# First layer of a four-layer kernel: batches taken in couples, both normalisations in one ScalarE instruction per tile, bias as a bf16 product

## The diff under test

The loop over batches is replaced by code written out for eight couples of batches, eight tiles each. ScalarE normalises x into XL, and y into the same tiles of XL, with one instruction per tile (scale and offset together); GpSimd works out the offset as minus the mean times the inverse root. The bias is one product of three bf16 rows that add up to the fp32 bias, in place of an fp32 product; the rows are prepared on VectorE. x is loaded in eight pieces, the first of them ahead of the constants, of which the identity comes alone and the rest last. The scan reads the one column of A as a broadcast operand. The rows of ones in K are filled half by GpSimd and half by ScalarE, and the attention constants are copied behind the last couple. y has four banks instead of two. The order of the work on each engine is in the loops over `step`. Most removed lines are left out, since they stand above.

```diff
@@ -24,6 +24,8 @@
 PAIRS = HEADS // 2
 GROUP = 4
 MASKED = 32
+COUPLES = B // 2
+PER = 2 * NT
 WIDE = D - MASKED
 STATE = 32
 FREQS = STATE // 2
@@ -244,37 +246,37 @@
 def first_layer(nc, io, X, XL, const, ident, minus_half, bank, sb, sem, scratch, w, attn):
...
+    BT, WT, Acol = sb("s1_BT", [P, P]), sb("s1_WT", [P, P]), sb("s1_A", [P, 1])
+    b_rows, b_left, b_parts = sb("s1_b_rows", [3, D]), sb("s1_b_left", [3, 2, D]), sb("s1_b_parts", [3, 4, D], BF16)
+    ones = sb("s1_ones", [3, P], BF16)
+    stats, moments = sb("s1_stats", [P, PER, 6]), sb("s1_moments", [P, 2, TILES, 2])
+    minus_mean, ve, rstd, offset = (sb(f"s1_{x}", [P, 2, COUPLES, PER]) for x in ("minus_mean", "ve", "rstd", "offset"))
+    xT, h = sb("s1_xT", [P, 4, T]), sb("s1_h", [P, 4, T])
+    ident_in, loaded, b_in, rest_in = sem("s1_ident_in"), sem("s1_loaded"), sem("s1_b_in"), sem("s1_rest_in")
+    x_in = [sem(f"s1_x{k}") for k in range(COUPLES)]
+    filled, parts_ready, weights_in = sem("s1_filled"), sem("s1_parts_ready"), sem("s1_weights_in")
+    var1, inverted1, var2, inverted2 = sem("s1_var1"), sem("s1_inverted1"), sem("s1_var2"), sem("s1_inverted2")
     xl_ready, turned, xT_ready, u_ready = sem("s1_xl_ready"), sem("s1_turned"), sem("s1_xT_ready"), sem("s1_u_ready")
     h_ready, y_ready, z_ready, added = sem("s1_h_ready"), sem("s1_y_ready"), sem("s1_z_ready"), sem("s1_added")
-    xT_bank, u_bank, y_bank = bank[0:2], bank[2:4], bank[4:6]
+    xT_bank, u_bank, y_bank = bank[0:2], bank[2:4], bank[4:8]
     x_dram = io["x"].rearrange("b (t p) f -> p (b t) f", p=P)
...
+    def couple(buf, k):
+        return buf[:, PER * k:PER * (k + 1), :]
     with nc.Block() as block:
         @block.sync
         def _(sp):
-            sp.dma_start(const[:, :], io["consts"][:, :]).then_inc(loaded, 16)
...
+            sp.dma_start(couple(X, 0), couple(x_dram, 0)).then_inc(x_in[0], 16)
+            sp.dma_start(ident, io["consts"][:, COLS["ident"][0]:COLS["ident"][1]]).then_inc(ident_in, 16)
+            sp.dma_start(BT[:, :], io["BT"][:, :]).then_inc(loaded, 16)
+            sp.dma_start(couple(X, 1), couple(x_dram, 1)).then_inc(x_in[1], 16)
+            sp.dma_start(b_rows[:, :], bcast_rows(io["b"], 3)).then_inc(b_in, 16)
+            sp.dma_start(Acol[:, :], column(io["A"])).then_inc(loaded, 16)
+            sp.dma_start(WT[:, :], io["WT"][:, :]).then_inc(loaded, 16)
+            for k in range(2, COUPLES):
+                sp.dma_start(couple(X, k), couple(x_dram, k)).then_inc(x_in[k], 16)
+            sp.dma_start(const[:, P:NCONST], io["consts"][:, P:NCONST]).then_inc(rest_in, 16)
             loads = list(weight_loads(w, io))
             for dst, src in loads:
                 sp.dma_start(dst, src).then_inc(weights_in, 16)
@@ -282,128 +284,180 @@
         @block.vector
         def _(dve):
...
-            nc.vector.tensor_copy(Arow[:, :], Acol[:, :].to_broadcast([P, T]))
...
-            pipeline(dve, STAGES, (0, x_stats), (1, normalise), (3, y_stats), (2, scan))
+            def stats_of(sources, k, n):
+                for j, src in enumerate(sources):
+                    nc.vector.bn_stats(stats[:, j, :], src)
+                dve.drain()
+                for j in range(PER):
+                    nc.vector.bn_aggr(moments[:, n, PER * k + j, :], stats[:, j, :])
+                dve.drain()
+                return nc.vector.tensor_scalar(ve[:, n, k, :], moments[:, n, PER * k:PER * (k + 1), 1], LN_EPS, None, ALU.add)
+            def bias_parts():
+                dve.wait_ge(b_in, 16)
+                dve.wait_ge(ident_in, 16)
+                left = (b_rows[:, :], b_left[:, 0, :], b_left[:, 1, :])
+                for n in range(3):
+                    nc.vector.tensor_copy(b_parts[:, n, :], left[n])
+                    dve.drain()
+                    if n < 2:
+                        nc.vector.tensor_tensor(left[n + 1], left[n], b_parts[:, n, :], ALU.subtract)
+                        dve.drain()
+                for n in range(3):
+                    nc.vector.tensor_scalar(b_parts[:, n, :], b_parts[:, n, :], ident[0:3, n:n + 1], None, ALU.mult)
+                dve.drain()
+                nc.vector.tensor_tensor(b_parts[:, 3, :], b_parts[:, 0, :], b_parts[:, 1, :], ALU.add)
+                dve.drain()
+                nc.vector.tensor_tensor(b_parts[:, 3, :], b_parts[:, 3, :], b_parts[:, 2, :], ALU.add).then_inc(parts_ready, 1)
+            def x_stats(k):
+                dve.wait_ge(x_in[k], 16)
+                stats_of([X[:, PER * k + j, :] for j in range(PER)], k, 0).then_inc(var1, 1)
+            def scan(k):
+                for b in (2 * k, 2 * k + 1):
+                    dve.wait_ge(u_ready, b + 1)
+                    if b >= 4:
+                        dve.wait_ge(y_ready, b - 3)
+                    nc.vector.tensor_tensor_scan(h[:, b % 4, :], Acol[:, :].to_broadcast([P, T]), u_bank[b % 2][:, :], 0.0, ALU.mult,
+                                                 ALU.add).then_inc(h_ready, 1)
+            def y_stats(k):
+                dve.wait_ge(y_ready, 2 * k + 2)
+                stats_of([y_bank[(2 * k + j // NT) % 4][:, j % NT * D:(j % NT + 1) * D] for j in range(PER)], k, 1).then_inc(var2, 1)
+            nc.vector.memset(minus_half[:, :], -0.5)
+            nc.vector.memset(ones[:, :], 1.0).then_inc(filled, 1)
+            for step in range(COUPLES + 2):
+                if step < COUPLES:
+                    x_stats(step)
+                if step == 0:
+                    bias_parts()
+                if step == 1:
+                    dve.wait_ge(loaded, 48)
+                if step >= 2:
+                    y_stats(step - 2)
+                if 1 <= step <= COUPLES:
+                    scan(step - 1)
         @block.gpsimd
         def _(pool):
...
+            nc.gpsimd.memset(attn["K"][32:SHIFTED, :, :, :], 1.0)
+            pool.drain()
+            pool.wait_ge(filled, 1)
+            def invert(k, n):
+                nc.gpsimd.tensor_tensor(rstd[:, n, k, :], ve[:, n, k, :], minus_half[:, 0:PER], ALU.pow)
+                nc.gpsimd.tensor_scalar(minus_mean[:, n, k, :], moments[:, n, PER * k:PER * (k + 1), 0], -1.0, None, ALU.mult)
                 pool.drain()
...
-            pipeline(pool, STAGES, (4, add), (0, invert_x), (3, invert_y))
+                return nc.gpsimd.tensor_tensor(offset[:, n, k, :], minus_mean[:, n, k, :], rstd[:, n, k, :], ALU.mult)
+            def invert_x(k):
+                pool.wait_ge(var1, k + 1)
+                invert(k, 0).then_inc(inverted1, 1)
+            def invert_y(k):
+                pool.wait_ge(var2, k + 1)
+                invert(k, 1).then_inc(inverted2, 1)
+            def add(k):
+                pool.wait_ge(z_ready, k + 1)
+                nc.gpsimd.tensor_tensor(couple(X, k), couple(X, k), couple(XL, k), ALU.add).then_inc(added, 1)
+            for step in range(COUPLES + 3):
+                if step < COUPLES:
+                    invert_x(step)
+                if step >= 3:
+                    add(step - 3)
+                if 2 <= step <= COUPLES + 1:
+                    invert_y(step - 2)
         @block.scalar
         def _(act):
...
+            act.wait_ge(ident_in, 16)
+            for p in range(2):
+                nc.scalar.activation(attn["K"][96:64 + SHIFTED, p, :, :].rearrange("r a t -> r (a t)"),
+                                     ident[96:64 + SHIFTED, 0:1].to_broadcast([SHIFTED - 32, PAIRS * T]), ACT.Identity, scale=0.0, bias=1.0)
+            def normalise_x(k):
+                act.wait_ge(inverted1, k + 1)
+                for j in range(PER):
+                    last = nc.scalar.activation(XL[:, PER * k + j, :], X[:, PER * k + j, :], ACT.Identity, scale=rstd[:, 0, k, j:j + 1],
+                                                bias=offset[:, 0, k, j:j + 1])
+                last.then_inc(xl_ready, 1)
+            def copy_xT(b):
                 act.wait_ge(turned, b + 1)
...
-                    nc.scalar.activation(z[:, p, t, :], y_bank[p][:, t * P:(t + 1) * P], ACT.Identity, bias=minus_mean[:, p, t:t + 1])
...
-                    last = nc.scalar.activation(z[:, p, t, :], z[:, p, t, :], ACT.Copy, scale=rstd[:, p, 1, t:t + 1])
+                if b >= 4:
+                    act.wait_ge(u_ready, b - 3)
+                nc.scalar.activation(xT[:, b % 4, :], xT_bank[b % 2][:, :], ACT.Copy).then_inc(xT_ready, 1)
+            def normalise_y(k):
+                act.wait_ge(inverted2, k + 1)
+                for j in range(PER):
+                    last = nc.scalar.activation(XL[:, PER * k + j, :], y_bank[(2 * k + j // NT) % 4][:, j % NT * D:(j % NT + 1) * D], ACT.Identity,
+                                                scale=rstd[:, 1, k, j:j + 1], bias=offset[:, 1, k, j:j + 1])
                 last.then_inc(z_ready, 1)
-            pipeline(act, STAGES, (4, normalise_y), (1, copy_xT))
+            def attention_constants():
+                act.wait_ge(rest_in, 16)
```

(89 more changed lines are left out.)

## The program it belongs to

```python
    def _L0_attn_ref(x, A, B, W, b):
        u = jnp.einsum('bld,nd->bln', x, B)
        aa = jnp.broadcast_to(A, u.shape)
        def combine(c1, c2):
            a1, b1 = c1
            a2, b2 = c2
            return (a1 * a2, a2 * b1 + b2)
        _, h = jax.lax.associative_scan(combine, (aa, u), axis=1)
        return jnp.einsum('bln,on->blo', h, W) + b
    ...
    x = x + _layernorm(_L0_attn_ref(_layernorm(x, axis=-1), L0_attn_A, L0_attn_B, L0_attn_W, L0_attn_b), axis=-1)
    ...
    return x
```

## Where the time went without the edit

| | us |
|---|---|
| time, median of 3 runs | 1678.98 (1678.23 to 1679.13) |
| time of the profiled execution | 1672.44 |
| its span on the core | 1670.7 |
| first statistics of x on VectorE begin | 14.96 |
| last residual addition of the first layer begins | 128.36 |
| first statistics of the second layer begin | 130.18 |

### Its profile

How to read it: one execution, slowest core, us unless ns; L and a number is a source line. 1 busy time by engine, 2 the same in 40 slices (tenths; PEclk the granted TensorE clock), 3 DMA queues, 4 the chain that set the end, 5 groups by cost and what they waited for, 6 DMA issues and landing times. The chain is left out here.

```text
span 1670.7 us, 35251 instructions
## 1 busy us (share of the span) xinstructions
PE 1342.4 (80%) x10200; PEld 788.7 (47%) x10200; DVE 1166.9 (70%) x3676; ACT 853.4 (51%) x1684; POOL 651.9 (39%) x847
## 2 busy tenths in 40 slices
PE   4776773799999999999888999999994650685996
PEld 2443332344444444444436777788771110344664
DVE  6767775777778787787725677777658738675663
ACT  2445674377777777777674444444441230004664
POOL 5556883233333333333332222222214200474664
PEclk9777896699999999999998999999997975557999
DMA  7001453011111111211100000000000000000011
GB/s 189 9 0 41 172 177 116 7 60 51 57 61 49 58 51 53 62 49 58 36 2 1 1 1 1 0 0 0 1 1 1 0 1 0 0 1 1 26 32 45
DMA packets 43502, 61.45 MB, mean 37 GB/s; under 512 B 6420, under 2 KB 31000, under 8 KB 43416
## 3 DMA queue, kind: packets, MB, share of 16 engines
q1 hardware_dynamic: 43416, 60.42, 11.3%
HBM read 38.12 MB, written 21.50 MB: 36 GB/s over the span
## 5 line engine op out<-in xcount | busy, mean ns | idle before, releaser
L946 DVE TENSOR_REDUCE a_neg<-bank 128x1 f32<-128x384 f32 (+3 forms) x768 | 421.5, 595 | 115.7 <-PE bank L830 112.8
L919 ACT ACTIVATE a_E<-bank 128x512 f32<-128x512 f32 (+2 forms) x768 | 362.9, 529 | 154.6 <-PE bank L815 147.5
L987 POOL TENSOR_SCALAR_AFFINE_SELECT a_E<-a_E 128x512 f32<-128x512 f32 x256 | 162.2, 634 | 304.2 <-ACT a_E L919 303.1
L822 PE MATMUL bank<-K,Q 48*128 48x128 bf16 (+3 forms) x1024 | 159.6, 311 | 56.3 <-DVE a_neg L946 38.1
L871 PE MATMUL bank<-a_E,V 128*9 128x512 f32 (+3 forms) x2048 | 186.6, 437 | 0.0
L815 PE MATMUL bank<-Q,K 51*128 51x512 bf16 (+3 forms) x1024 | 160.0, 307 | 17.5 <-ACT a_E L919 8.3
L830 PE MATMUL bank<-maskb,identb 64*128 64x128 bf16 x2048 | 141.6, 223 | 0.0
L815 PEld LDWEIGHTS bank<-Q,K 51*128 51x128 bf16 x1024 | 48.5, 93 | 185.8 <-ACT a_E L919 125.0
L830 PEld LDWEIGHTS bank<-maskb,identb 64*128 64x128 bf16 x2048 | 107.5, 98 | 36.7 <-issue 3.1
L1154 ACT ACTIVATE e_G<-bank 128x512 f32<-128x512 f32 x112 | 61.6, 595 | 100.8 <-PE bank L1110 55.4
L1125 PEld LDWEIGHTS bank<-down,e_H 128*128 128x128 f32 x768 | 93.2, 192 | 10.2 <-issue 7.7
(11 more groups left out here) (265 smaller groups left out, 2919.4 us busy)
## 6 DMA issues: line engine op xcount, KB each, us to landing
qk_parts<-q_parts SPq DMA_DIRECT2D x16, 768.0 KB, 4.8
Q<-qk_parts SPq DMA_DIRECT2D x64, 96.0 KB
K<-qk_parts SPq DMA_DIRECT2D x64, 96.0 KB
v_ones<-q_v SPq DMA_DIRECT2D x16, 288.0 KB, 5.3
V<-v_ones SPq DMA_DIRECT2D x16, 288.0 KB, 5.3
Q<-qk_parts SPq DMA_DIRECT2D x64, 64.0 KB
K<-qk_parts SPq DMA_DIRECT2D x64, 64.0 KB
out<-X SPq DMA_DIRECT2D x16, 256.0 KB, 2.3
```

The lines of the kernel that those rows point to most:

```text
L822: return nc.tensor.matmul(bank_of_max(("max", g, 2 * k + x, 0))[:, at:at + wide], Q[rows, mp, h // 2, qt * P:(qt + 1) * P], K[rows, mp, h ...
L919: nc.scalar.activation(E[g % 2][kt][:, heads[0]:heads[-1] + 1:2, :], bank_of_score(("score", g, 2 * k + x, 0))[:, 0:len(heads) * wide].rea ...
L946: nc.vector.tensor_reduce(out=neg[:, 1 - p, qt, x, pair:pair + nh], in_=bank_of_max(("max", g, 2 * k + x, 0))[:, 0:nh * wide].rearrange("p ...
L987: nc.gpsimd.affine_select(out=E[g % 2][kt][:, :, 0:P], in_=E[g % 2][kt][:, :, 0:P], compare_op=ALU.is_ge, fill=0.0, base=0, pattern=[[0, G ...
```

## Timing with the edit

Run time went up by 1.5%.

The kernel with the change took 1703.64 us (median; 1702.38 to 1704.42) against 1679.06 us for the kernel before: ratio 1.0154, 95% interval 1.0136 to 1.0171 (the two medians alone give 1.0146). It is slower by 24.6 us; the prediction was 38 us slower. The profiled execution took 1704.42 us.

A forecast was written before the change was run, and what follows sets the result against it. The prediction took a closed chain through the engines to bound the first layer: 24 us, six steps of 20, then 27, ending near 170 instead of 129.6. Some 40 us later, a little off for the clock: 1717 us, range 1701 to 1728.

The forecast's parts named there:

- a closed chain in each step: First layer: statistics of couple k, inversion, normalising, transposes, output of k-2, y statistics and scans in sequence, about 20 us.
- The terms of the step: First layer, one couple: estimated durations from statistics to scans plus hops, given as about 20 us together.
- hops: First layer: a separate allowance in the couple's step, beside the engines' operations, put at 0.7 us.
- ScalarE's term: First layer: eight ScalarE tiles of normalising in a couple's step, put at 2.4 us.
- Six steps: First layer: the closed steps between the start and the draining, put at 20 us each.
- near 7 us: First layer of the kernel before: time a batch takes, scans following each other by that; 13 to 14 us a couple.
- an end near 170 us in place of 129.6, some 40 us later: End of the first layer: 24 us before the closed steps, six steps of 20, then 27 of draining.
- the draining: End of the first layer, after the six closed steps: put at 27 us.
- The clock: Granted clock, with more idle TensorE: should stay low; a little was taken off the time for it.
- The rival on the other side: First layer: chain overlaps, VectorE's 8 us a couple limits; layer ends near 95 us, kernel 1645 us; faster given 0.05.

The follow-up runs named there:

- the third trace of before: The kernel before, unchanged, profiled a third time in the hope of catching an execution of 1678 us or more; this execution took 1677.13 us.

## Looking back

### Why the prediction was right in direction and 13 us too high

**The main cause, as forecast: a closed chain in each step.** The prediction read from the order of the work that in one step VectorE takes the statistics of couple k and then waits for the output of couple k-2, which TensorE has behind the transposes of couple k, and these need the statistics just taken. The trace of the change shows the ring, 20.07 us long, and VectorE waits 12.7 us of it for one output; before, two batches took 12.7 us in all. Two runs show that the order of the work is what costs. With the same work, and only the statistics and inversion of x done one couple earlier, the layer ended 46 us earlier and the kernel took 1659.6 us, 1.0% faster than before. Of the 7.7 us that a step gained there, an estimated 2.3 to 3.2 are TensorE's products at its faster level, which came with the shorter waits. With the order alone put into the kernel before, and none of the other changes, a batch went from 6.4 to 12 us and the kernel to 1754.5 us, 76 us more than before. So the rest of the change was worth something (26 us less busy time on VectorE, a bias product of 0.60 us where fp32 took 2.07, half as many steps): it gave back about 51 of these 76 us, which was not enough.

**The terms of the step.** Forecast about 20 us for a couple: statistics 2.8, inversion 2.4, ScalarE 2.4, transposes 2.1 to 2.4, outputs 5.0, y statistics 2.8, scans 2.45, hops 0.7. Measured 2.6, 2.2, 3.2, 1.9, 5.15, 2.6, 2.33, with the hops inside these. ScalarE's term was clearly off: eight tiles took 3.19 us, where they had been costed from the old pass that applies only an offset, 1.14 us for four. And the forecast terms add up to 20.7 to 21.0, not 20. Six steps took 118.3 us for a forecast of 120; that this is so close is partly luck, since the term that was too small was made up for by several that were a little too large and by the rounding. The prediction also put a batch of the kernel before at near 7 us; from first to last scan the mean is 6.4, and 7.2 is the longest. The forecast did not rest on it.

**The step that was mis-sized: "an end near 170 us in place of 129.6, some 40 us later", taken over whole into the kernel's time.** First, the layer ended at 165.55, not 170: the statistics of the third couple began at 21.7 us, where 24 was put, and the draining took 25.6 us in place of 27. Second, 129.6 us was the shortest of three traces of the kernel before; the second layer began at 129.9, 132.2 and 133.2 us in them and at 165.9 after, so the layer cost 32.7 to 35.9 us. Third, the prediction let the other layers stand still. The next two took 776.3 us after and 778.8 to 780.3 before, the rest 760.2 against 761.9 to 762.0. That returns 4.2 to 5.7 us, by the trace of before that is taken. Against the third trace of before the sum is 32.7 - 4.0 - 1.7 = 27.0 us, the difference of the two spans (1702.4 and 1675.4); the medians differ by 24.6, because that trace's 1677.1 us lie 1.9 below the median of before and the profiled 1704.4 us lie 0.8 above the median after. The measured 1703.6 us thus lie near the lower end of the stated range, 1701 to 1728. What made the later layers shorter was not tested; the kernel before with only the order changed also has 760.5 us in the rest, so that part of it needs nothing else of the change.

**The clock.** The prediction took the clock for low, because TensorE would idle more, and subtracted a little for a faster one. The granted clock from 40 to 100 us was 0.74 before and 0.56 after. It followed the chain, and its mean did not set the step: products added in TensorE's idle stretches brought the mean to 0.83 and left the step at 19.7 us, while TensorE still idled 5 us ahead of the transposes, and these and the first outputs ran at the slower level. With every product of the chain at the faster level the step would be an estimated 17 us, still above the 12.7 of before; no run had that. Where the chain itself was opened, the clock rose to 0.80 without added work, and the four output products of a batch shrank from 2.08 to 1.16 us. The Trainium skill (TensorE: Matmul & The Clock Gate, "What's actually happening") says that the slower level is the default and activity releases it; the traces agree with the direction, 0.56 with the long waits and 0.80 with the short ones.

**The rival on the other side** in the prediction was an overlap in which VectorE's own 8 us a couple is the limit, with the kernel at 1645 us. The order as written excludes it. With the statistics taken ahead, the layer came to 12.0 us a couple and the kernel to 1659.6 us, so even the opened chain stays above that bound.

**What a partial repair shows.** Putting TensorE's output ahead of the transposes gave 1675.0 us, and a couple in 15.5 us from the fourth on: the first ring was open, and one through GpSimd (addition 2.35 us, inversion for y, then inversion for x) and ScalarE became the longest. I had expected 12.5 to 13 us, since I followed only VectorE and TensorE.

### What to carry to other kernels

With in-order engines tied by semaphores, walk round the program order of one step before adding up busy times: if the first operation of a step on one engine feeds, through the others, the operation that the same engine waits for later in that step, the step costs the sum of the durations, and work taken off any engine in it saves no more than its own term. One stage of distance is then worth much: here the statistics of x one couple earlier took 46 us off the layer, and turned a change that lost 24.6 us into one that gained 19. After opening one ring, look for the next one on the engine whose queue was not touched.

### What the runs showed of the hardware that was not expected

With 24 products more in TensorE's stream of the first layer, the attention layer (the third block of the program) took 28 us longer, although its code was the same. The instruction loads there, from the records of the DMA queues in a stretch of 536 us each (packets, MB, share of 16 engines), the change as it is first and then with the added products:

```profile
q8 instruction: 17, 0.28, 0.2%
...
q8 instruction: 61, 1.00, 0.8%
```

In the change as it is, the 17 loads lie at the two ends of the stretch, and none falls between 471 and 836 us, where the loop runs; the other kernels compared here have such a stretch of 365 to 367 us too. With the added products a load came about every 10 us all through, TensorE stalled five times, about 75 us apart, for 3.8 to 4.2 us before the score products (at most 1.7 in the change as it is), waiting for nothing that the profile shows, and the clock dropped to its slower level five times between 489 and 796 us, each time about when such a stall ended; in the change as it is it had stayed at the faster one there. The five stalls are about 20 of the 28 us. The Trainium skill (Runtime: NRT & Kernel Launch, "Instruction fetch mechanics") says that a branch taken to code outside the lines held on the chip has to fetch it before the engine goes on; that agrees with a loop whose body was held in one build and not in the other. That the shift in the code's place did it was not shown by a run of its own. The time of a kernel with added instructions is thus read from the stretch that they are in, not from the total.
